# Loading two 1 MB weights in four pieces each, with a new order of all five engines' work, in a fused four-layer graph network

**Profile.** One profiled execution on the slowest core, in us unless ns is written; L12 is line 12 of the kernel. 1 busy time (PEld: TensorE's weight loads), 2 busy tenths in 40 slices (PEclk: granted clock), 3 DMA queues, 4 the chain that ended last, 5 costly groups with the idle time before them and its releaser, 6 DMA issues.

```text
span 395.5 us, 9213 instructions; the slowest of 8 cores (390.4 to 395.5 us)
## 1 busy us (share of the span) xinstructions
PE 376.4 (95%) x3312; PEld 329.1 (83%) x3312; DVE 298.2 (75%) x711; ACT 255.1 (64%) x521; POOL 93.1 (24%) x103
## 2 busy tenths in 40 slices
PE   8899997999999999999999999999899999999991
PEld 8778886788988788989889888997798888889990
DVE  4699997898657698686789979778567886345685
ACT  2699997899986577886988987874225143121330
POOL 2100026056920013027400250011750100021231
PEclk9999999899999999999999999999999999999997
DMA  7789579910000575013074850013300000000011
GB/s 175 231 184 205 140 171 285 233 36 2 2 2 0 133 179 117 2 34 103 17 172 90 206 186 2 3 28 142 126 0 2 1 2 2 0 2 0 2 54 53
DMA packets 16044, 32.86 MB, mean 83 GB/s; under 512 B 2816, under 2 KB 2816, under 8 KB 15488
## 3 DMA queue, kind: packets, MB, share of 16 engines
q1 hardware_dynamic: 16000, 32.28, 31.9%
HBM read 14.44 MB, written 1.05 MB: 39 GB/s over the span
## 4 chain that ended last, share of the span: by engine, by line
PE 72%; DVE 4%; issue 2%; ACT 1%; POOL 1%; DVEq 0%
PE all_turn_bank L933 10%; PE all_dense L318 8%; PE all_dense L320 8%; PE all_dense L319 8%; PE all_mix_bank L947 6%; PE all_bank L318 5%; PE all_score_bank L926 5%; PE all_bank L320 5%; PE all_bank L319 5%; PE all_bank L1197 4%; PE all_bank L1196 3%; PE all_dense L906 1%; PE all_bank L1200 1%; PE all_bank L1209 0%; PE all_dense L1070 0%
## 5 line engine op out<-in xcount | busy, mean ns | idle before, releaser
L1257 ACT ACTIVATE all_prob<-all_prob,all_low 128x512 f32<-128x512 f32 x128 | 91.8, 720 | 4.0 <-DVE all_low L1503 3.7
L933 PE MATMUL all_turn_bank<-shared_ident,all_prob 128*128 128x128 f32 x512 | 72.6, 275 | 0.0
L933 PEld LDWEIGHTS all_turn_bank<-shared_ident,all_prob 128*128 128x128 f32 x512 | 59.8, 141 | 11.2 <-issue 3.0
L926 PE MATMUL all_score_bank<-all_stack 128*128 128x512 f32 x128 | 49.8, 443 | 3.3 <-DMA all_stack<-shared_parts 2.1
L1263 ACT ACTIVATE all_probT<-all_turn_bank 128x512 f32<-128x512 f32 x76 | 43.5, 592 | 12.6 <-PE all_turn_bank L933 12.5
L1503 DVE CUSTOM_DVE_ANT_0 all_prob<-all_score_bank,shared_no_edge 128x512 f32<-128x512 f32 x64 | 42.6, 685 | 6.6 <-PE all_score_bank L926 4.6
L1503 DVE CUSTOM_DVE_ANT_0 all_prob<-all_score_bank,shared_bias_arrived 128x512 f32<-128x512 f32 x64 | 42.2, 684 | 5.0 <-PE all_turn_bank L933 4.3
L1511 DVE COPY all_probT<-all_turn_bank 128x512 f32<-128x512 f32 x52 | 35.2, 684 | 4.3 <-PE all_turn_bank L933 4.1
L947 PE MATMUL all_mix_bank<-all_probT,all_value 128*32 128x128 f32 x1024 | 34.0, 280 | 0.0
L947 PEld LDWEIGHTS all_mix_bank<-all_probT,all_value 128*32 128x32 f32 x1024 | 27.0, 111 | 5.4 <-issue 5.0
L926 PEld LDWEIGHTS all_score_bank<-all_stack 128*128 128x128 f32 x128 | 21.7, 189 | 8.0 <-DMA all_stack<-shared_parts 3.0
(11 more groups left out here) (376 smaller groups left out, 1077.7 us busy)
## 6 DMA issues: line engine op xcount, KB each, us to landing
all_stack<-shared_parts SPq DMA_DIRECT2D x64, 128.0 KB, 2.4
all_stack<-shared_adj SPq DMA_DIRECT2D x48, 128.0 KB, 3.7
all_stack<-all_hidden SPq DMA_DIRECT2D x16, 128.0 KB, 2.5
shared_xres<-x SPq DMA_DIRECT2D x4, 256.0 KB, 6.6
shared_gelu<-adj SPq DMA_DIRECT2D x2, 512.0 KB, 10.0
shared_adj_arrived<-adj SPq DMA_DIRECT2D x2, 512.0 KB, 10.7
...
shared_w2l_arrived<-L_gnn_w SPq DMA_DIRECT2D x1, 1024.0 KB, 12.0
```

Of the source, the lines that this page charges most:

```text
L926: pe.matmul(score_bank[:, n % SCORES], stack[b][:, 0, h, q * P:(q + 1) * P], stack[b][:, 1, h], start=True, stop=True).then_inc(scores, 1)
L933: mm = pe.transpose(turn_bank[:, n % 2, b * P:(b + 1) * P], prob[:, n % PROBS, b * P:(b + 1) * P], ident[:])
L1257: act.activation(prob[:, n % PROBS], prob[:, n % PROBS], ACT.Exp, bias=low[s][:, column(i, g):column(i, g) + 1], scale=-1.0, accum_out=tot ...
```

**Old kernel.**

| what | before |
| --- | --- |
| time, median of 3 | 398.62 us |
| profiled execution, time | 398.06 us |
| its span, slowest core | 395.5 us |
| PE busy | 376.4 us (95%) |
| DVE busy | 298.2 us (75%) |
| ACT busy | 255.1 us (64%) |
| chain that ended last, PE's share | 72% |
| `w1`, `w2` load, issue to landing | 9.6 us, 12.0 us |
| median stack transfer, issue to landing | 2.4 us from `shared_parts`, 3.7 us from `shared_adj` |

**Task.**

```python
# layer 0: 8 heads of 32; the adjacency is also the edge value
nx = layer_norm(x, ln1)
q, k, v = heads(nx @ wq + bq), heads(nx @ wk + bk), heads(nx @ wv + bv)
bias = where(adj > 0, 0.1 * adj * adj, -inf)
x1 = x + softmax(q @ k.T / sqrt(32) + bias) @ v @ wo + bo
x  = x1 + gelu(layer_norm(x1, ln2) @ w1 + b1) @ w2 + b2     # w1 256x1024, w2 1024x256
# layer 1: 8 heads, masked; layer 2: one head of 256, masked
x = layer_norm(x + masked_attention(x, adj, Wq, Wk, Wv) @ Wo + bo)   # twice, own weights
# layer 3: for labels 1..4 the mean of the neighbours with that label, then a GRU cell
agg = concat(mean over {n: adj[m, n] == d} of x[n] for d in 1..4)
x = layer_norm(gru(relu(agg @ Wd.T + bd), x))
```

**Patch.** Both weight loads become four DMAs each (`bigw.0` to `.3` are `w1`, `.4` to `.7` `w2`), placed singly among the stack transfers: `w1` among those of the first graph and the start of the second, `w2` from the third stack transfer of the second graph on. The adjacency of the first graph is loaded ahead of the second's. The loads of the next layer's weights and its row vectors come later in the list. The warm-ups ahead of the first transposes are 14 instead of 18 + 2 + 3 (the 3 now stand behind the first transposes). The lists of all engines are rearranged around this; the steps on them are the same.

```diff
-WARM = (18, 2, 3, 5, 8, 5, 8)
+WARM = (14, 0, 3, 5, 8, 5, 8)
+PIECES = 4
...
         "pe": """
-            warm.0@0 warm.1@0 warm.2@0 turna.0@0 turna.1@0 warm.3@0 qk.0@0 qk.1@0 v.0@0 v.1@0 qk.2@0 qk.3@0 turna.0@1
-            score.0@0 score.1@0 score.2@0 turna.1@1 warm.4@0 score.3@0 score.4@0 turn.0@0 turn.1@0 score.5@0 v.0@1
...
+            warm.0@0 turna.0@0 turna.1@0 warm.2@0 warm.3@0 qk.0@0 qk.1@0 v.0@0 v.1@0 qk.2@0 qk.3@0 score.0@0 score.1@0
+            score.2@0 turna.0@1 turna.1@1 turn.0@0 score.3@0 score.4@0 score.5@0 turn.1@0 warm.4@0 score.6@0 score.7@0
...
         "sp": """
-            loadx.0@0 loadx.1@0 firstw.0@0 firstw.1@0 columns.0@0 firstw.2@0 loadadj.0@1 loadx.0@1 loadadj.1@1
-            loadadj.0@0 loadx.1@1 loadadj.1@0 stack0.0@0 stack0.1@0 stack0.2@0 stack1.0@0 stack0.3@0 stack1.1@0
-            stack1.2@0 stack1.3@0 firstw.3@0 nextw.2@2 stack0.0@1 rows.0@0 stack0.1@1 firstw.4@0 stack0.2@1 stack0.3@1
-            loadrows.0@2 nextw.0@2 firstw.5@0 stack1.0@1 stack1.1@1 stack1.2@1 nextw.1@2 stack1.3@1 stack0.0@2
...
+            loadx.0@0 loadx.1@0 columns.0@0 firstw.0@0 firstw.1@0 loadadj.0@0 firstw.2@0 loadx.0@1 loadx.1@1
+            loadadj.1@0 firstw.3@0 loadadj.0@1 stack0.0@0 stack0.1@0 stack0.2@0 bigw.0@0 loadadj.1@1 stack0.3@0
+            bigw.1@0 stack1.0@0 stack1.1@0 bigw.2@0 stack1.2@0 stack1.3@0 stack0.0@1 stack0.1@1 bigw.3@0 rows.0@0
+            stack0.2@1 bigw.4@0 stack0.3@1 bigw.5@0 stack1.0@1 stack1.1@1 stack1.2@1 stack1.3@1 nextw.2@2 bigw.6@0
+            nextw.0@2 bigw.7@0 nextw.1@2 stack0.0@2 stack0.1@2 stack0.2@2 stack0.3@2 loadrows.0@2 stack1.0@2
...
+                    elif k == "bigw":
+                        key = ("w1", "w2")[i // PIECES]
+                        part = arrived[key].rearrange("p a b -> p (a b)").shape[1] // PIECES
+                        piece = slice(i % PIECES * part, (i % PIECES + 1) * part)
+                        sp.dma_start(arrived[key].rearrange("p a b -> p (a b)")[:, piece],
+                                     w[key].rearrange("p a b -> p (a b)")[:, piece]).then_inc(first_loaded[key], 16)
...
-                        pool.wait_ge(first_loaded[key], 16)
+                        pool.wait_ge(first_loaded[key], 16 * PIECES)
```

More of the change, by code:

```diff
@@ L87 @@
[L87 to L91, removed]
@@ L117 @@
[L117 to L121, removed]
@@ new lines @@
+            score.2@0 turna.0@1 turna.1@1 turn.0@0 score.3@0 score.4@0 score.5@0 turn.1@0 warm.4@0 score.6@0 score.7@0
+            score.8@0 turn.2@0 turn.3@0 v.0@1 turn.4@0 turn.5@0 v.1@1 turn.6@0 score.9@0 turn.7@0 score.10@0
+            score.11@0 qk.0@1 score.12@0 turn.8@0 score.13@0 turn.9@0 qk.1@1 turn.10@0 score.14@0 turn.11@0 score.15@0
+            mix.0@0 mix.1@0 turn.12@0 score.16@0 score.17@0 turn.13@0 score.18@0 turn.14@0 qk.2@1 turn.15@0 score.19@0
+            score.20@0 score.21@0 turn.16@0 turn.17@0 mix.2@0 turn.18@0 score.22@0 score.23@0 turn.19@0 score.24@0
@@ new lines @@
+            mix.3@0 turn.20@0 turn.21@0 score.25@0 qk.3@1 turn.22@0 turn.23@0 score.26@0 score.27@0 score.28@0
+            turn.24@0 turn.25@0 score.29@0 mix.4@0 score.30@0 turn.26@0 score.31@0 turn.27@0 score.0@1 turn.28@0
+            score.1@1 turn.29@0 mix.5@0 turn.30@0 turn.31@0 score.2@1 score.3@1 score.4@1 turn.0@1 mix.6@0 mix.7@0
+            spread.0@0 spread.1@0 score.5@1 turn.1@1 turn.2@1 score.6@1 score.7@1 turn.3@1 score.8@1 turn.4@1
+            project.0@0 project.1@0 turn.5@1 score.9@1 score.10@1 turn.6@1 turn.7@1 score.11@1 mix.0@1 turn.8@1
@@ new lines @@
+            turn.9@1 score.12@1 score.13@1 score.14@1 turn.10@1 turnb.0@0 turnb.1@0 score.15@1 turn.11@1 score.16@1
+            mix.1@1 mix.2@1 score.17@1 score.18@1 turn.12@1 turn.13@1 up.0@0 score.19@1 turn.14@1 up.1@0 turn.15@1
+            turn.16@1 score.20@1 up.2@0 up.3@0 score.21@1 turn.17@1 score.22@1 up.4@0 mix.3@1 down.0@0 turn.18@1
+            turn.19@1 score.23@1 down.1@0 up.5@0 score.24@1 turn.20@1 up.6@0 score.25@1 score.26@1 up.7@0 turn.21@1
+            mix.4@1 turn.22@1 score.27@1 turn.23@1 down.2@0 down.3@0 turn.24@1 score.28@1 turn.25@1 turna.0@2
@@ new lines @@
+            turna.1@2 turn.26@1 score.29@1 turn.27@1 score.30@1 score.31@1 qk.0@2 turn.28@1 qk.1@2 turn.29@1 turn.30@1
+            mix.5@1 mix.6@1 turn.31@1 spread.0@1 spread.1@1 mix.7@1 qk.2@2 score.0@2 qk.3@2 v.0@2 score.1@2
+            project.0@1 score.2@2 project.1@1 turn.0@2 turn.1@2 score.3@2 score.4@2 turn.2@2 score.5@2 v.1@2 turn.3@2
+            score.6@2 score.7@2 turn.4@2 score.8@2 turnb.0@1 turnb.1@1 turn.5@2 score.9@2 mix.0@2 score.10@2 turn.6@2
+            up.0@1 up.1@1 score.11@2 turn.7@2 turn.8@2 score.12@2 up.2@1 up.3@1 up.4@1 score.13@2 turn.9@2 score.14@2
@@ new lines @@
+            score.15@2 down.0@1 turn.10@2 turn.11@2 mix.1@2 score.16@2 down.1@1 turn.12@2 score.17@2 score.18@2
+            turn.13@2 up.5@1 up.6@1 turn.14@2 score.19@2 turn.15@2 up.7@1 turn.16@2 score.20@2 mix.2@2 mix.3@2
+            turn.17@2 down.2@1 turn.18@2 score.21@2 score.22@2 down.3@1 turn.19@2 score.23@2 turn.20@2 turna.0@3
+            score.24@2 score.25@2 turna.1@3 score.26@2 turn.21@2 turn.22@2 mix.4@2 turn.23@2 score.27@2 qk.0@3
+            turn.24@2 score.28@2 score.29@2 qk.1@3 turn.25@2 score.30@2 fold.0@2 turn.26@2 turn.27@2 mix.5@2
@@ new lines @@
+            score.31@2 turn.28@2 turn.29@2 qk.2@3 turn.30@2 score.0@3 turn.31@2 mix.6@2 mix.7@2 spread.0@2 score.1@3
+            spread.1@2 turn.0@3 fold.1@2 score.2@3 qk.3@3 score.3@3 score.4@3 score.5@3 turn.1@3 turn.2@3 project.0@2
+            score.6@3 project.1@2 turn.3@3 score.7@3 turn.4@3 score.8@3 score.9@3 turn.5@3 turn.6@3 score.10@3 v.0@3
+            score.11@3 score.12@3 turn.7@3 turn.8@3 score.13@3 v.1@3 turn.9@3 score.14@3 turn.10@3 mix.0@3 mix.1@3
+            score.15@3 score.16@3 turn.11@3 turnx.0@2 turnx.1@2 turn.12@3 turn.13@3 score.17@3 mix.2@3 score.18@3
@@ new lines @@
+            query.0@2 turn.14@3 query.1@2 value.0@2 score.19@3 turn.15@3 turn.16@3 score2.0@2 score.20@3 turn.17@3
+            score2.1@2 turn2.0@2 turn.18@3 score.21@3 score.22@3 turn.19@3 score.23@3 value.1@2 score.24@3 score.25@3
+            score2.2@2 turn.20@3 turn.21@3 score2.3@2 turn2.1@2 score.26@3 turn.22@3 mix.3@3 mix2.0@2 turn.23@3
+            score.27@3 score.28@3 score.29@3 turn2.2@2 turn.24@3 turn.25@3 score.30@3 mix2.1@2 turn.26@3 score.31@3
+            turn2.3@2 mix2.2@2 turn.27@3 mix.4@3 turn.28@3 turn.29@3 mix2.3@2 turn.30@3 turn.31@3 spread.0@3 mix.5@3
@@ new lines @@
+            mix.6@3 mix.7@3 spread.1@3 turnout.0@2 warm.6@2 turnout.1@2 project.0@3 project.1@3 map.0@2 map.1@2
+            map.2@2 map.3@2 end_turnx.0@1 end_turnx.1@1 end_label.0@0 end_label.1@0 end_query.0@1 end_label.2@0
+            end_query.1@1 end_value.0@1 end_label.3@0 end_score.0@1 end_value.1@1 end_score.1@1 end_score.2@1
+            end_label.4@0 end_label.5@0 end_label.6@0 end_label.7@0 end_turn.0@1 end_score.3@1 end_map.4@0
+            end_turn.1@1 end_mix.0@1 end_map.5@0 end_turn.2@1 end_mix.1@1 end_map.6@0 end_turn.3@1 end_mix.2@1
@@ new lines @@
+            end_map.7@0 end_mix.3@1 end_label.8@0 end_label.9@0 end_label.10@0 end_label.11@0 end_turnout.0@1
+            end_turnout.1@1 end_label.12@0 end_label.13@0 end_label.14@0 end_label.15@0 end_map.0@1 end_map.1@1
+            end_map.2@1 end_map.3@1 end_turn3.0@0 end_turn3.1@0 end_label.0@1 end_label.1@1 end_label.2@1
+            end_label.3@1 end_gate.0@0 end_gate.1@0 end_label.4@1 end_label.5@1 end_gate.2@0 end_label.6@1
+            end_label.7@1 end_map.4@1 end_map.5@1 end_gate.3@0 end_map.6@1 end_map.7@1 end_gate.4@0 end_label.8@1
@@ L132 @@
+            end_label.9@1 end_label.10@1 end_label.11@1 end_label.12@1 end_label.13@1 end_gate.5@0 end_label.14@1
+            end_turn3.0@1 end_turn3.1@1 end_label.15@1 end_gate.6@0 end_gate.7@0 end_gate.0@1 end_turn3.2@1
+            end_gate.1@1 end_turn3.3@1 end_gate.2@1 end_turnn.0@0 end_gate.3@1 end_turnn.1@0 end_gate.4@1 end_gate.5@1
+            end_gate.6@1 end_gate.7@1 end_gate.8@1 end_gate.9@1 end_gate.10@1 end_gate.11@1 end_turnn.0@1
             end_gate.12@1 end_gate.13@1 end_gate.14@1 end_gate.15@1 end_turnn.1@1
@@ L160 @@
[L160 to L164 removed]
+            whi.0@0 whi.1@0 linea.0@0 fhia.0@0 fhia.1@0 whi.2@0 steep.0@0 square.0@0 qhi.0@0 qhi.1@0 steep.1@0 whi.3@0
@@ new lines @@
+            val.0@0 square.1@0 val.1@0 steep.0@1 qhi.2@0 square.0@1 qhi.3@0 exp.0@0 linea.0@1 exp.1@0 copy.0@0
+            fhia.0@1 copy.1@0 exp.2@0 fhia.1@1 exp.3@0 exp.4@0 copy.2@0 copy.3@0 exp.5@0 exp.6@0 val.0@1 exp.7@0
+            copy.5@0 steep.1@1 exp.8@0 square.1@1 exp.9@0 val.1@1 exp.10@0 copy.9@0 exp.11@0 qhi.0@1 copy.10@0
+            exp.12@0 exp.13@0 copy.11@0 exp.14@0 copy.12@0 exp.15@0 exp.16@0 qhi.1@1 exp.17@0 copy.15@0 qhi.2@1
+            exp.18@0 exp.19@0 copy.17@0 exp.20@0 copy.19@0 exp.21@0 exp.22@0 copy.20@0 exp.23@0 exp.24@0 exp.25@0
@@ new lines @@
```

(103 more changed lines are left out.)

116 lines of the change are left out of this document (1 added, 115 removed).

**Forecast.** TensorE was taken to bound the kernel, busy 95% of the span with 72% of the chain that ended last. The terms summed to 398.6 - 1.5 - 3.0 = 394.1 us; the prediction was 394.2 us, range 390.8 to 398.2 us.

**After the run.** The edit cost 2.2% of the run time.

The changed kernel takes 406.6 us (405.92 to 408.72, four runs) against 398.59 us for the kernel before, a ratio of 1.0217 with a 95% interval of 1.0158 to 1.0275. It is slower by 8 us where 4.4 us less was forecast.

The account below looks back on a forecast made before the run.

Parts of the forecast that it names:

- The warm-ups: At the start: with 14 warm-ups the first transposes can start 2.2 us earlier, of which 1.5 us is counted as gain.
- The stall near 66 us: Second graph's scores: 2.1 us wait for stack transfers plus 1.7 us slow clock; up to 3.8 us gained, 3.0 counted.
- Much of that is off TensorE's path.: Six more DMA issues and three quarters of a megabyte among first graph's stack transfers, mostly off TensorE's path; no size given.
- The way to a slower kernel: Stall moves to first graph's stack transfers behind `w1`, about 401 us; chance of slower by over 0.3% was 0.11.

**Why the prediction was wrong.**

The main cause of the 8 us is where the weight pieces stand: ahead of transfers that the scores wait for, in a queue with no room. With the same engine lists and the eight pieces moved behind each graph's stack transfers the kernel took 400.9 us instead of 406.6 us; with the adjacency and the next query weights put forward as well it took 398.8 us, the time before (ratio 0.9995, 0.9964 to 1.0026). Neither half of the change by itself is better: with the old order of DMA issues under the new lists the kernel took 407.2 us, and with the new order under the old lists 405.1 us.

- **The warm-ups.** Forecast: the first transposes start 2.2 us earlier, and 1.5 us of it stays. On the core that it was read from, the first half was right to a tenth: 7.42 us instead of 9.64 us. But that core was the latest of the eight; on the median core the transposes start 1.0 us earlier (7.5 instead of 8.5 us). Of the second half, 0.2 us is left at the first product on the median core and 0.8 us at the first score, with one step of four transposes less ahead of it. The first product waits 1.0 to 1.6 us for VectorE to split the transposed rows, not for a split of the weights, and on six cores the first score then waits 0.8 to 1.2 us for its stack transfer, where before one core waited 0.8 us and one 0.4 us. The term was mis-sized, but this is not what turned the sign.
- **The stall near 66 us.** Forecast: the stack transfers no longer queue behind 1 MB loads, the wait of 2.1 us and 1.7 us of slow clock go, and 3.0 us are gained. This step failed. The transfers issued from 45 to 70 us do land sooner, in the median of each core after 2.8 to 4.0 us instead of 5.5 to 7.6 us. But they are issued later: the second graph's first stack transfer at 48.0 to 53.0 us instead of 43.7 to 45.6 us. Some 3 us of that is the lists' own, as it shows also with all pieces moved behind the stack transfers (46.6 to 48.8 us); the rest goes with the stall before it (53.0 us on the core with 2.4 us of it). So the scores waited 1.2 to 2.9 us near 66 us on every core, where before the longest such wait was 1.9 us and three cores had under 1 us.
- **"Much of that is off TensorE's path."** Forecast: three quarters of a megabyte of weights goes among the first graph's stack transfers, and the sum has no term for it. This was the decisive error, and half an adjacency (512 KB), which the forecast does not mention, went there too. The DMA engines were already busy 80% to 88% from 20 to 40 us. Landing went from 2.4 us to between 5.2 and 8.0 us, and TensorE, which had not waited once from 25 to 50 us (25.0 us busy of 25.0 us on all eight cores), lost 0.9 to 2.8 us there. A better place was visible in the trace of before: from 40 to 45.5 us the DMA engines were busy 29% to 68%. With the four pieces of the first weight put behind the first graph's last stack transfer (issued at 37 to 41 us, landed by 44 to 48 us), those of the second behind the second graph's transfers and the adjacency in front, no score waited for a stack transfer between 25 and 80 us.
- **The way to a slower kernel, with its 401 us.** The mechanism was named rightly, a stall that moves to the first graph's transfers with the slow clock behind it, but as one stall instead of two. On the slowest core they are 6.7 us of waits and an estimated 4.2 us of slow clock, against 2.1 and 1.7 us before.
- **The size of the gain at best.** Even with the waits near 35 and 66 us gone, in the run of 398.8 us, the kernel only equals the one before. The 1.7 us of slow clock were read from one core; near 66 us before, no other core of the profiled execution showed a clock below 1.00. On the median core the first graph's attention then ends 0.8 us earlier than before (66.9 to 67.7 us) and the second's 2.1 us earlier (127.3 to 129.4 us). The next stage takes 72.6 us instead of 71.1 us, of which some 1.2 us are a `mix` and a `score` step that the new lists put into it. The gain is then lost in layer 1's second graph, whose attention ends at 258.5 us on the median core, against 258.7 us before: near 206 us the scores wait 0.4 to 1.8 us for stack transfers on every core, where before two cores waited 0.2 us. No run here takes that wait away.

The Trainium skill (DMA: Bandwidth & Descriptors, "Queues, rings and completion order") says that descriptors of one issuing engine are taken in ring order on each DMA engine. The traces agree: a 128 KB stack transfer lands in 2.4 us behind other stack transfers alone and in 7.3 us (median of core 2) behind pieces and adjacency as well.
